# A decoder layer with two mixtures of experts: sorting the last group's first experts into tiles, and loading the down bias with the weights

### Which function is being tuned?

```python
_layernorm(x) = (x - mean) / sqrt(var + 1e-5)
x = x + moe_1(_layernorm(x))            # f32, x is (16, 128, 128): 2048 tokens of 128
x = x + cross_attention(_layernorm(x), ctx_512)
x = x + moe_2(_layernorm(x))

# moe_1: state-space scan per sequence, then 4 experts, the best one for each token
flat    = ssm_out.reshape(-1, 128)
routing = softmax(flat @ Wr + br)
hid     = silu(flat @ up_w[e] + up_b[e])                 # 128 -> 512, 4 experts
all_out = hid @ down_w[e] + down_b[e]                    # 512 -> 128
out     = ssm_out + all_out[argmax(routing)] * max(routing)   # then layernorm, ln_w, ln_b

# moe_2: 8 experts, the best two for each token, with a capacity of 640 rows an expert
gates, idx = top_k(softmax(x @ wg), 2)                   # gates divided by their sum
y = silu(rows_of_expert @ fc1_w[e].T + fc1_b[e]) @ fc2_w[e] + fc2_b[e]
res = hidden + sum(gates * y)                            # then layernorm, gamma, beta
```

### What was edited?

Three things. First, the last group's first experts (group DENSE = 3, the only one that no longer runs all four experts on all its tokens) are sorted like the second experts: the group's four tiles become a new stage 0 of 4 + 4 - 1 = 7 sorted tiles, with places counted in slot 69, four scatters in slot 70, the tiles in slots 76 to 79, a gather in slot 81 and the weighted sum in slot 82. The up weights, down weights and biases of both sets of experts lie in one DRAM table of twelve, and the last group's attention begins in slot 84 instead of 86. Second, the table holds each expert's down bias repeated on 128 partitions, so a tile's load grows from 1024 to 1152 floats a partition; the matmul that put the bias into the accumulator is gone, and VectorE adds the bias as it copies the result out. A slot of the weight ring is now free when the tile's chunk of up to four tiles has been copied out, not when the tile's last matmul is done. Third, from slot 86 on one and two tiles alternate for 16 slots, then two a slot; the last stage's eight scatters stand in slot 101 and the first gather behind all slots.

```diff
-STAGES = 3
-BOUNDS = (0, 8, 12, TILES)
-MTS = [2 * (BOUNDS[s + 1] - BOUNDS[s]) + E2 - 1 for s in range(STAGES)]
+DENSE = G - 1
+STAGES = 4
+BOUNDS = (None, 0, 8, 12, TILES)
+MTS = [GT + E1 - 1] + [2 * (BOUNDS[s + 1] - BOUNDS[s]) + E2 - 1 for s in range(1, STAGES)]
...
+LAST_LAG = 20
...
-        if k == NS * (g + 1) + 22 + at_step:
+        if k == NS * (g + 1) + (22 if g < G - 1 else LAST_LAG) + at_step:
...
+SEND_FROM = [None, 76, 87, 101]
+SEND_PACE = [None, 2, 2, 8]
...
+        found += [(s, r, i) for n, (r, i) in enumerate(todo) if k == SEND_FROM[s] + n // SEND_PACE[s]]
     return found
-FFN_SLOT = NS * G + 22
-FFN_PACE = 2
+SORT_SLOT, ROWS_SLOT, BACK_SLOT, ADD_SLOT = 69, 70, 81, 82
+MIX_SLOT = 76
+FFN_SLOT = 86
+PACED = 16
 def ffn_at(k):
-    n = FFN_PACE * (k - FFN_SLOT)
-    return [t for t in range(n, n + FFN_PACE) if 0 <= t < FIRST_TILE[-1]]
+    if MIX_SLOT <= k < MIX_SLOT + 4:
+        return list(range(2 * (k - MIX_SLOT), min(2 * (k - MIX_SLOT) + 2, MTS[0])))
+    n = k - FFN_SLOT
+    if n < 0:
+        return []
+    before = [0]
+    for q in range(n + 1):
+        before.append(before[-1] + ((1, 2)[q % 2] if q < PACED else 2))
+    return [t for t in range(MTS[0] + before[n], MTS[0] + before[n + 1]) if t < FIRST_TILE[-1]]
...
+def downs_at(k):
+    done = [t - 1 for t in ffn_at(k) if t and t != MTS[0]]
+    return done + [MTS[0] - 1] if MTS[0] - 1 in ffn_at(k) else done
...
-        wts = nc.dram_tensor("wts", [E2, P, 2 * HID], F32)
+        wts = nc.dram_tensor("wts", [E2 + E1, P, 2 * HID + P], F32)
...
+            def sort_places():
+                v.wait_ge(cnt_ps, 1)
+                cum = bank[MIX_BANK][:, 0:GT * E1].rearrange("p (i e) -> p i e", e=E1)
+                tot = bank[MIX_BANK][:, GT * E1:2 * GT * E1].rearrange("p (i e) -> p i e", e=E1)
+                link(v.tensor_reduce(count2[:, 0:E1], tot.rearrange("p i e -> p e i"), AX.X, ALU.add))
+                lead_tiles(E1)
+                link(v.tensor_scalar(off1[:, 0, :], lead2[:, 0:E1], float(P), -1.0, ALU.mult, ALU.add))
+                for j in range(GT - 1):
+                    link(v.tensor_tensor(off1[:, j + 1, :], off1[:, j, :], tot[:, j, :], ALU.add))
+                link(v.tensor_tensor(off1[:], off1[:], cum, ALU.add))
+                at["cnt"] = n[0]
+                link(v.tensor_tensor(off1[:], off1[:], oh1[:], ALU.mult))
+                link(v.tensor_reduce(spos[:], off1[:], AX.X, ALU.add))
+                link(v.tensor_copy(sposu[:], spos[:]))
+                at["spos"] = n[0]
+            def add_rows():
+                g = DENSE
+                v.wait_ge(gathered, 16 * GT)
+                v.wait_ge(yrow_done, 1)
+                for j, i in enumerate(tiles_of(g)):
+                    do(v.scalar_tensor_tensor(acc[:, i, :], back[:, j, :], rz[:, 0, i:i + 1], acc[:, i, :],
+                                              ALU.mult, ALU.add))
+                at["acc", g, E1 - 1] = n[0]
...
-                do(v.tensor_copy(yst[:, c % Y_RING, 0:len(tiles), :],
-                                 tiles3(bank[DOWN2_BANKS[c % 2]][:, 0:len(tiles) * P])))
+                for lo, hi in ring_runs(tiles, W_RING):
+                    here = slice(lo - tiles[0], hi - tiles[0])
+                    do(v.tensor_tensor(yst[:, c % Y_RING, here, :],
+                                       tiles3(bank[DOWN2_BANKS[c % 2]][:, here.start * P:here.stop * P]),
+                                       wring[:, lo % W_RING:lo % W_RING + hi - lo, 2 * HID:2 * HID + P], ALU.add))
...
+                if last_mix(k, 2):
+                    choose_expert()
+                if k == SORT_SLOT:
+                    sort_places()
+                    owners(0, E1, C_UPB, E2)
+                    inverse_sum(DENSE, 0)
+                if k == ADD_SLOT:
+                    add_rows()
...
+                load(wts[e, :, HID:2 * HID].rearrange("p (t d) -> p t d", t=FT),
+                     fc2_w[e].rearrange("(t p) d -> p t d", p=P), st_w)
+            for e in range(E1):
+                load(wts[E2 + e, :, HID:2 * HID].rearrange("p (t d) -> p t d", t=FT),
+                     down_w[e].rearrange("(t p) d -> p t d", p=P), st_w)
+            load(wts[E2:E2 + E1, :, 0:HID], up_w, st_w)
+            for first, b, ne in ((0, fc2_b, E2), (E2, down_b, E1)):
+                load(wts[first:first + ne, :, 2 * HID:2 * HID + P], b.unsqueeze(1).broadcast_to([ne, P, P]), st_w)
             for s in range(STAGES):
                 for c in range(CHUNKS[s]):
                     lo, hi = c * GW, min((c + 1) * GW, MTS[s] * P)
                     load(srt[s][lo:hi, :].rearrange("(p r) d -> p r d", p=P), blank[:, 0:(hi - lo) // P, :], zeroed)
             sp.wait_ge(fcT_done, E2)
-            sp.wait_ge(ld_fc2, 16 * E2)
-            load(wts[:].rearrange("e p n -> p e n"), wring[:], st_w)
+            load(wts[0:E2, :, 0:HID].rearrange("e p n -> p e n"), wring[:, :, 0:HID], st_w)
...
-                    sp.wait_ge(st_w, 16)
-                e = sp.value_load(owner_no[0:1, t:t + 1], min_val=0, max_val=E2 - 1)
+                    sp.wait_ge(st_w, 16 * N_WTS)
+                e = sp.value_load(owner_no[0:1, t:t + 1], min_val=0, max_val=E2 + E1 - 1)
                 if t >= W_RING:
-                    sp.wait_ge(dn2_ps, t - W_RING + 1)
+                    sp.wait_ge(dve_done, at["yst", chunk_of(t - W_RING)])
...
+            for t in range(FFN_TILES):
+                if t == 3:
                     sp.wait_ge(summed, UNITS)
                     rows_in(0)
-                if t == FIRST_TILE[1] - 3:
+                if t == MTS[0] + W_RING:
                     rows_in(1)
-                if t == FIRST_TILE[2]:
+                if t == FIRST_TILE[2] - 3:
                     rows_in(2)
-                if t < FFN_TILES:
-                    weights(t)
-                done = t - W_RING
-                if done >= 0 and done == chunk_tiles(chunk_of(done))[-1]:
-                    rows_out(chunk_of(done))
+                if t == FIRST_TILE[3] + 4:
+                    rows_in(3)
+                if t >= W_RING:
+                    rows_out_to(chunk_tiles(chunk_of(t - W_RING))[-1])
+                weights(t)
+            rows_out_to(FFN_TILES - 1)
...
+            def sort_rows():
+                pool.wait_ge(zeroed, 16 * N_ZERO)
+                pool.wait_ge(yrow_done, 1)
+                pool.wait_ge(dve_done, at["spos"])
+                for j, i in enumerate(tiles_of(DENSE)):
+                    pool.indirect_dma_start(srt[0][:], bass.IndirectOffsetOnAxis(ap=sposu[:, j:j + 1], axis=0),
+                                            acc[:, i, :], None, bounds_check=MTS[0] * P - 1,
+                                            oob_is_err=False).then_inc(scattered[0], 16)
+            def rows_back():
+                for c in range(CHUNKS[0]):
+                    pool.wait_ge(st_y[c % Y_RING], 16)
+                for j in range(GT):
+                    pool.indirect_dma_start(back[:, j, :], None, ysrt[0][:],
+                                            bass.IndirectOffsetOnAxis(ap=sposu[:, j:j + 1], axis=0),
+                                            bounds_check=MTS[0] * P - 1, oob_is_err=False).then_inc(gathered, 16)
...
+                if k == ROWS_SLOT:
+                    sort_rows()
+                if k == BACK_SLOT:
+                    rows_back()
                 for s, r, i in sends_at(k):
                     dispatch(s, r, i)
-                if k == FETCH_SLOT:
-                    fetch(0)
-            for i in range(BOUNDS[-2], TILES):
-                for r in range(2):
-                    dispatch(STAGES - 1, r, i)
+            fetch(0)
...
-                pe.matmul(o, owner_col[:, t:t + 1].to_broadcast([E2, P]), bias2[:], start=True, stop=False)
                 for f in range(FT):
                     ins = pe.matmul(o, hidF[:, t % HID_RING, f, :], wring[:, t % W_RING, HID + f * P:HID + (f + 1) * P],
-                                    start=False, stop=(f == FT - 1))
+                                    start=(f == 0), stop=(f == FT - 1))
...
+                    o = claim(MIX_BANK, (yrow_done, 1))
+                    for j, i in enumerate(tiles_of(DENSE)):
+                        ins = pe.transpose(o[:, j * P:(j + 1) * P], yD[:, i * P:(i + 1) * P], ident[:])
+                    ins.then_inc(yT_ps, 1)
+                if last_mix(k, 3):
+                    o = claim(MIX_BANK, (dve_done, at["cnt"]))
+                    pe.wait_ge(dve_done, at["oh1"])
+                    flat = oh1_bf[:].rearrange("p i e -> p (i e)")
+                    pe.matmul(o[:, 0:GT * E1], tri[:], flat, start=True, stop=True)
+                    pe.matmul(o[:, GT * E1:2 * GT * E1], ones_bf[:], flat, start=True, stop=True).then_inc(cnt_ps, 1)
+                if (g := dense_at(k, 6)) is not None:
```

More of the change, by code:

```diff
@@ L81, in mix_at, with dense_at, last_mix @@
     return g if r == 0 and 0 <= g < G else None
+def dense_at(k, step):
+    g = mix_at(k, step)
```

(121 more changed lines are left out.)

33 lines of the change are left out of this document (13 added, 20 removed).

### Where does the old version spend its time?

One profiled execution on the slowest core, in us unless ns is written; L12 is line 12 of the kernel. 1 busy time (PEld: TensorE's weight loads), 2 busy tenths in 40 slices (PEclk: granted clock), 3 DMA queues, 4 the chain that ended last, 5 costly groups with the idle time before them and its releaser, 6 DMA issues. The chain is left out here.

```text
span 528.0 us, 7436 instructions
## 1 busy us (share of the span) xinstructions
PE 395.5 (75%) x2214; PEld 292.6 (55%) x2214; DVE 312.8 (59%) x865; ACT 284.6 (54%) x583; POOL 222.6 (42%) x265
## 2 busy tenths in 40 slices
PE   2236649598969997899979485399899999199900
PEld 1112325264646565556746365398798888198800
DVE  4388999569998999998333822641131263524213
ACT  2636754787887975873667341344646544036600
POOL 3525753446356554545132436143011347452052
PEclk9999867799998999999969877569999999669965
DMA  4995025000000000000000361437678763946141
GB/s 125 303 254 224 2 104 214 0 1 1 1 0 2 0 1 1 1 1 1 2 0 2 115 239 45 116 107 235 216 242 254 229 209 109 378 147 189 61 124 30
DMA packets 41832, 56.60 MB, mean 107 GB/s; under 512 B 6272, under 2 KB 29504, under 8 KB 41792
## 3 DMA queue, kind: packets, MB, share of 16 engines
q1 hardware_dynamic: 39656, 51.90, 30.3%
q0 software_dynamic: 2048, 4.20, 2.6%
q10 hardware_dynamic: 88, 0.03, 0.0%
HBM read 41.83 MB, written 14.29 MB: 106 GB/s over the span
## 5 line engine op out<-in xcount | busy, mean ns | idle before, releaser
L1146 POOL TENSOR_TENSOR yD<-yD,hh 128x512 f32<-128x512 f32 x64 | 84.3, 1317 | 102.5 <-DVE hh L585 97.6
L1268 ACT ACTIVATE hid<-bank,up_bias 128x128 f32<-128x128 f32 x212 | 60.3, 371 | 78.3 <-PE bank L1470 78.3
L1434 PE MATMUL bank<-yD,w 128*128 128x512 f32 x128 | 72.7, 652 | 15.8 <-ACT hid L1254 15.3
L550 DVE TENSOR_TENSOR_SCAN hh<-a,bank 128x512 f32<-128x512 f32 x64 | 77.8, 1215 | 1.4 <-DVE flags L529 0.4
L1443 PE MATMUL bank<-w,hid 128*128 128x128 f32 x512 | 75.6, 296 | 0.0
L1443 PEld LDWEIGHTS bank<-w,hid 128*128 128x128 f32 x512 | 69.7, 208 | 9.4 <-issue 5.9
L1470 PE MATMUL bank<-a,wring 128*128 128x128 f32 x424 | 62.7, 297 | 11.6 <-DVE a L784 11.6
L1425 PE MATMUL bank<-rows,selid 99*128 99x512 bf16 x128 | 47.2, 456 | 25.8 <-DVE hh L585 23.8
L1470 PEld LDWEIGHTS bank<-a,wring 128*128 128x128 f32 x424 | 58.1, 213 | 12.7 <-DVE a L784 12.2
L1489 PE MATMUL bank<-wring,hid 128*128 128x128 f32 x424 | 65.1, 299 | 0.0
L1489 PEld LDWEIGHTS bank<-wring,hid 128*128 128x128 f32 x424 | 54.5, 201 | 6.8 <-issue 0.9
(11 more groups left out here) (208 smaller groups left out, 589.6 us busy)
## 6 DMA issues: line engine op xcount, KB each, us to landing
wring<-wts SPq DMA_DIRECT2D x53, 512.0 KB, 4.9
wts<-wring SPq DMA_DIRECT2D x1, 4096.0 KB, 12.4
srt<-yst SPq DMA_DIRECT2D x11, 256.0 KB, 3.9
hh<-srt SPq DMA_DIRECT2D x11, 256.0 KB, 4.0
ysrt<-yst SPq DMA_DIRECT2D x11, 256.0 KB, 2.7
wring<-in_L_ffn_fc_w_dram SPq DMA_DIRECT2D x8, 256.0 KB, 4.8
x_tok<-in_x_dram SPq DMA_DIRECT2D x4, 256.0 KB, 3.8
w<-in_L_attn_up_w_dram SPq DMA_DIRECT2D x1, 1024.0 KB
```

Source lines behind the costliest of these rows:

```text
L550: ins = v.tensor_tensor_scan(state_of(k), decay_of(k).rearrange("p j n -> p (j n)"), drive_of(k), 0.0, ALU.mult, ALU.add)
L1146: pool.tensor_tensor(grp(yD, g), grp(yD, g), read_of(k), ALU.add).then_inc(summed, 1)
L1268: ins = act.activation(hidF[:, t % HID_RING, f, :], bank[UP_BANKS[t % 2]][:, f * P:(f + 1) * P], ACT.Silu, bias=up_bias[:, t, f:f + 1])
L1434: pe.matmul(bank[UP_BANKS[f % 2]][:, 0:width(g)], w1[:, e, f * P:(f + 1) * P], grp(yD, g), start=True, stop=True).then_inc(up_ps, 1)
```

### How fast was the old version?

| | before |
|---|---|
| median of 3 executions | 527.4 us (526.25 to 533.43) |
| profiled execution | 529.79 us, span 528.0 us |
| granted TensorE clock, mean of the span | 0.883 |
| TensorE matmul busy | 395.5 us (75%) |
| VectorE / ScalarE / GpSimd busy | 312.8 / 284.6 / 222.6 us |
| DMA moved | 56.60 MB, mean 107 GB/s |

### Faster or slower?

Change in run time: +1.9%.

The changed kernel takes 536.5 us (median of 10, 533.0 to 538.9), the kernel before 526.7 us in the same comparison: a ratio of 1.0188, with a 95% interval of 1.0158 to 1.0218. It is slower by some 10 us. The profiled execution has a span of 535.5 us against 528.0 us.

What follows compares the result with a forecast made beforehand. The prediction took TensorE to bound the kernel from 350 to 448 us; gains of 14 (tiles) + 5 (pause) + 9 (last stage) + 2 (head) = 30 us gave 497 us, range 480 to 515 us.

Steps and rivals of the forecast that it cites:

- The step on the bias: Second experts' tiles, 350 to 448 us: without the 0.41 us bias matmul a tile takes 1.98 us; about 35 tiles give 14 us.
- The 0.73: DMA share forecast for the second experts' stream: weights grow by an eighth, some 235 GB/s need a share near 0.73.
- the stream stays TensorE's: Second experts' tiles: TensorE, busy 95.8 of 98 us, should remain the bound despite weights larger by an eighth.
- the way to the other side: Head 15 us longer and chunk-freed weight slots eating the stream's 14 us: about 526 us, no change; within 2%: 0.09.
- The step on the last stage: Last stage, 15 tiles, 43 us: loses 15 x 0.41 us and some of its slow-clock start, 9 us gained.
- the room that the prediction counted on: VectorE, busy 27 of 98 us from 350 to 448 us, has room for the bias add.
- The step on the head: Ahead of the stream: dense experts leave TensorE, a serial chain of seven tiles replaces them; 2 us gained.
- a head 15 us longer as a risk: Head: GpSimd waits in order for stage 0's results with scatters behind it, lengthening it by 15 us.
- The step on the pause: TensorE's 10.77 us wait for the last stage's rows shrinks to an estimated 6 us: 5 us gained.

### Why was the prediction wrong?

The forecast was 497 us; measured were 536.5 us against 526.7 us before, a ratio of 1.0188 (1.0158 to 1.0218), on the edge between "within 2%" (chance 0.09) and "slower" (0.05). The forecast added up four stretches: 14 us less in the first 38 tiles of the second experts, 5 us less in the pause before the last stage, 9 us less in the last stage, 2 us less ahead of them. The spans of the two profiles differ by 7.5 us. Against the forecast the head is off by 20.5 us, the last stage by 12.4, the tiles by 2.1, the pause by 1.3, and the part behind the last matmul, forecast as unchanged, by 1.2 us.

**The main cause is the late release of the weight ring.** With the bias in the same ring slot as the weights, a slot is free only when VectorE has copied out a chunk of up to four tiles, and the next loads are issued behind that. With a ring of its own for the bias, slots released by the tile's last matmul and stores issued behind the weights (below: the early release), the changed kernel took 509.1 us instead of 536.5 us: a ratio of 0.9621 to the kernel before instead of 1.0188, with all bytes still loaded. In the kernel before with nothing but the bias part of the change, the ring and the release alone, with the stores' order untouched, took the time from 530.1 to 508.4 us: 18 us faster than the kernel before instead of 3 us slower. How the 27 us of the sorted kernel divide between the release and the stores' order was not separated.

**The step on the bias.** The prediction took 0.41 us of bias matmul off each tile and expected TensorE to keep bounding the stream, since DMA would need a share of only 0.73. The 0.41 us was too small: a tile went from 2.39 to 1.78 us, 0.61 us less. Over 38 tiles that is 23 us, and with the early release they gained 22.4 us (113.4 to 91.0). The 0.73 came true by luck: it scales the bytes and leaves the time at 98 us. In the 84 us that the forecast itself left, the same bytes are, by an estimate from the same row, 274 GB/s at a share of 0.85. The kernel with the early release, which ran the tiles at that pace (38 in 91.0 us), showed 277 GB/s at 0.85; the changed kernel showed 0.73 because TensorE stood waiting.

The step that failed is the conclusion that the stream stays TensorE's. A mean share below 1 says that the transfers fit, not that they are asked for in time. TensorE waited for weights 10.7 us at five places and 5.0 us at a sixth, labelled as issue and as VectorE's statistics; four of these waits, 5.5 us, lie in the 38 tiles, the two longest in the last stage. The tiles still gained 11.9 us. The prediction had named this stall as the way to the other side, as something that could cancel its 14 us, and gave it too little chance.

**The step on the last stage.** Expected were 9 us less; measured were 3.4 us more, 46.4 instead of 43.0 us. VectorE had the room that the prediction counted on (busy 37 of 101.5 us in the tiles), but here its copies stand in program order behind the final normalization of other groups. A chunk whose last matmul ended at 487.5 us was copied out at 492.6 us, its slots' new weights were issued at 494.5 us, and TensorE went on at 498.5 us. With the early release the stage took 32.4 us, 10.6 us less than before: the step was right in the work and wrong in leaving VectorE's order out.

**The step on the head.** Expected were 2 us less; measured were 18.5 us more: the second experts began at 353.0 instead of 334.5 us. The prediction saw the serial chain that sorting puts in (scatter, load, seven tiles, store, gather) and priced it as no more than the dense work it replaces. The timelines of GpSimd and VectorE in the changed kernel show its end:

```profile
327.72 0.98 POOL L1215 DMA_INDIRECT srt<-xn,posu  x1 [0.30 <-issue]
332.82 1.07 POOL L1234 DMA_INDIRECT z<-ysrt,sposu  x1 [4.12 <-DMA ysrt<-yst]
...
344.73 0.98 POOL L1215 DMA_INDIRECT srt<-xn,posu  x1 [0.30 <-issue]
```

```profile
339.35 1.14 DVE L706 SCALAR_TENSOR_TENSOR acc<-z,rz,acc 128x128 f32<-128x128 f32 x4 [14.99 <-DMA z<-ysrt,sposu]
...
352.22 0.69 DVE L857 COPY a<-bank 128x512 f32<-128x512 f32 x1
```

GpSimd waits 4.1 us for the seven tiles' store, gathers, and only then sends the last six scatters; VectorE stands still for 15 us until the gather lands, and copies the second experts' first rows at 352.2 us, behind the last group's normalization. The prediction had named a head 15 us longer as a risk, for the scatters behind the gather; the length came, that reason did not hold. Moving all scatters ahead of the gather, in one execution, made the last one start 18 us earlier and the second experts begin at the same time, 352.5 us. So it is the chain of the seven tiles itself, with the steps of the last group behind it, and not the scatters behind the gather. Moving the tiles four slots up gave 4.5 us there, as the count for the second experts slipped behind them.

**The step on the pause.** Expected were 5 us less, measured 3.7 us (11.7 to 8.0): right. With the early release it is 6.0 us less. The reason is as forecast: the last of the group's eight scatters started at 418.0 us, with 14 of the 38 tiles still to come, where before the change it started at 441.9 us, 6 us before their end.

**What the sorting is worth.** With the bias in a ring of its own and the last group left dense, the kernel took 508.4 us; sorted, with the slots of the change, 509.1 us. The dense one begins the second experts 15.3 us earlier and gives back 10.2 us in the pause and 3.6 us in the tiles: a wash. Which share of the repayment is the pace of the tiles and which is the shorter first part was not separated. With the chunk-wise release it is no wash: the bias part alone took 530.1 us, the whole change 536.5 us. So about 3 of the 10 us lost against the kernel before came with the bias and its release, and some 6 us with the sorting, the slots and the stores' order, which no run took apart.

### What carries over to other kernels?

Before something is put into a ring slot beside data that another engine reads, look at who reads it last: the slot lives until then, and with it the prefetch. Here a bias of one eighth of the load, read in chunks of four by an engine with other work ahead of it, cost 22 us with the last group dense and, with the stores' order, 27 us with it sorted. In this profile a mean DMA share of 0.73 together with waits of the consumer that no engine explains meant loads that were issued late: follow one such wait back to the issue of its load, and from there to the semaphore that held the issue.

### What was not expected of the hardware?

A wait of 5 us costs more than 5 us. The two pauses of the last stage are 10.2 us together, and the stage was 14.0 us longer than without them. Behind both pauses the next up matmuls took 2.05 us where 1.06 us is usual, and the granted clock of that stage was 0.85 against 0.93 without the pauses. From 473 to 477 us, with TensorE busy throughout, it was 1.00; from 484 to 486 us, behind the first pause, 0.50; from 487.5 to 492 us, one tile on, 1.00 again. TensorE fell from its upper level of 2.4 GHz to the lower of 1.2 GHz while idle, and rose again behind the next tiles. The Trainium skill, page "TensorE: Matmul & The Clock Gate", section "Part 1: The HAM clock gate", states these two levels, the lower one for an idle array; these rows agree.

With the bias in a ring of its own, DMA moved a mean of 277 GB/s over the 91 us of the tiles at a share of 0.85, and no wait of TensorE for weights is left in its profile; the 242 GB/s at 0.73 of the changed kernel was the rate at which the loads had been asked for, not a limit.
